# Attention's split of the maxima: two subtractions go from VectorE to GpSimd, with a full copy by ScalarE

## The chip, the core and the metric

The kernel runs on one core of a Trainium2 chip. The metric is the device time of one execution in microseconds, median of the runs. The core has TensorE (PE, matrix products), VectorE (DVE), ScalarE (ACT), GpSimd (POOL) and SyncE (SP, which here only issues DMAs). Each engine takes its instructions in the order in which they were written and waits on semaphores; data goes between them through SBUF and PSUM.

## The reference

The input is 4 images of 64x64 tokens with 128 channels. Layer 0 is a hybrid of convolutions and a state scan in four directions. Layer 1 is, after a norm, causal attention over 4096 tokens with 8 heads of 16 channels, and then a mixture of 8 experts of which 2 are taken. Only attention is touched here:

```python
x = _L0_conv_ref(x, ...)
t = _to_tokens(x)
t = t + _L1_attn_ref(_ln_t(t), L1_attn_w_attn, L1_attn_w_proj)
t = t + _L1_ffn_ref(_ln_t(t), ...)

att = jnp.einsum('bqhd,bkhd->bhqk', q, k) * scale
att = jnp.where(causal[None, None, :, :], att, -jnp.inf)
att = jax.nn.softmax(att, axis=-1)
out = jnp.einsum('bhqk,bkhd->bqhd', att, v).reshape(Bt, Tt, Ct)
```

## The kernel before

The program is a row of stages: scan (until about 4540 us), attention (4550 to 7615 us), experts (to the end). Attention goes over 8 units, each one image and one group of 4 heads. A unit has 8 query blocks of 512 tokens; block i goes over 4(i+1) tiles of 128 keys, so a unit has 144 steps (`PLACES`), each one tile of keys against one block of queries for the 4 heads, in two halves p of 2 heads. Blocks start at steps 0, 4, 12, 24, 40, 60, 84 and 112 (`STEPS`).

In each step TensorE writes two tiles of scores (L1502, 128 keys by 2x512 queries), ScalarE makes exponentials of them (L1603, `weigh`), and TensorE sums the values with them (L1550) into `ps_o`. The softmax subtracts each query's maximum, and that must be known before. So beside the steps runs a second line of work, about two items in a step, for blocks four ahead: TensorE computes scores the other way round (L1489, queries in rows), and VectorE takes the maxima (L1656, `maximum`). Both kinds of tiles share one ring of three PSUM slots in one order written out by hand (`RING_ORDER`): a slot goes to its next user when `weighed` or `maxed` of the user three places before is there (`free_slot`). `ring_order` halves the items of a step in early and late ones.

When the last item of a block is in, its set of maxima is finished: VectorE negates it (L1663, `negate_maxima`), TensorE turns it to 16 rows of 128 (L1558, `turn_maxima`, into the PSUM tile `ps_x`), and it is split in three float16 parts that become three more rows of the queries, so that the score product itself subtracts the maximum:

- `first_part` (ScalarE, L1616): `m_row[0]` is the turned set, rounded to float16
- `after_first_part` (VectorE, L1669): `m_rest` is the turned set minus `m_row[0]`, read from PSUM
- `second_part` (ScalarE, L1620): `m_row[1]` is `m_rest`, rounded
- `third_part` (VectorE, L1674): `m_row[2]` is `m_rest` minus `m_row[1]`
- `move_maxima` (SyncE, L1410 and L1413): stores the three parts to DRAM and loads them into the rows of `q_sb`

`TURN_STEPS` comes out as 20, 43, 70, 101, 105, 112, 124 and 139 for the eight sets of a unit. ScalarE makes the first part at the end of the step after, VectorE the rest two steps after, in the middle of its step, ScalarE the second part at the end of the third, VectorE the third part in the middle of the fourth. There are 64 such sets, and 4 more in a prologue (`PROLOGUE_ITEMS`, 4551 to 4652 us), which finds the maxima of the first unit's first 4 blocks before any step; there VectorE makes the rest and the third part right behind the negation of each set, before the maxima of the next block.

When a block's steps are over, ScalarE copies `ps_o` out (L1610). Four of its rows are the sums of the exponentials. `divide` on SyncE stores them, loads them with another layout (L1421), VectorE inverts them (L1680, `invert`), SyncE stores the inverse (L1423) and loads it to all rows (L1427), GpSimd multiplies (L1649), SyncE stores the result (L1430). The inversion of a block has a fixed step in VectorE's order (`INVERT_STEPS`): block 0's at step 15 of the unit, and then 23 (block 1), 33, 43 (block 3), 63, 87 and 115 (block 6); block 7's at step 7 of the next unit. On VectorE it stands between the early and the late items of its step. GpSimd does nothing else in attention. SyncE works block by block: loads for later, `move_maxima` of the sets that the block turns, then `divide`.

Of the kernel before, what the change touches and what calls it, by code (L numbers as in the profile page):

```python
# [27 lines left out]
P = 128  # L28
# [1290 lines left out]
def turned_in(x):  # L1319

    return [(k, j) for k, j in enumerate(TARGETS) if TURN_STEPS[k] == x]


def attention(nc, c, c16, d, q_parts, k_parts, k_ones, values, maxima, shares, attended):
# [5 lines left out]
    with ExitStack() as ctx:  # L1330
# [5 lines left out]
        v_sb = sb("v_sb", [P, GROUPS, TILES, P])  # L1336
        weights = sb("weights", [P, 2, PAIRS, SIDES, BANK])
        top, neg = sb("top", [P, SIDES, PAIRS, BLOCK_TILES, QBLOCKS]), sb("neg", [P, TOP])
        m_rest, m_row = sb("m_rest", [TOP, P]), sb("m_row", [TOP, PARTS, P], F16)
        o_sb, inverse, o_out = sb("o_sb", [P, 2, BANK]), sb("inverse", [P, BANK]), sb("o_out", [P, BANK])  # L1340
        sums, share = sb("sums", [P, SHARE]), sb("share", [P, SHARE])
        ring = [pb(f"ring{i}", SIDES * BANK) for i in range(RING_A)]
        ps_o, ps_x = pb("ps_o"), pb("ps_x")
        names = ("ones_loaded kv_loaded q_loaded scored weighed summed max_scored maxed negated turned "
                 "m_hi_done m_rest_done m_mid_done m_lo_done m_stored m_loaded o_copied sums_loaded inverted rows_stored inverse_loaded scaled o_stored").split()
        (ones_loaded, kv_loaded, q_loaded, scored, weighed, summed, max_scored, maxed, negated, turned,
         m_hi_done, m_rest_done, m_mid_done, m_lo_done, m_stored, m_loaded, o_copied, sums_loaded, inverted, rows_stored, inverse_loaded, scaled, o_stored) = map(sem, names)
        block = ctx.enter_context(nc.Block())
        PROLOGUE_ITEMS = [(m, j, kk, p, t) for m, (j, kk, p, t) in
                          enumerate((j, kk, p, t) for j in range(AHEAD) for kk in range(j + 1)  # L1350
# [119 lines left out]
        def _(pe):  # L1470
# [83 lines left out]

            def turn_maxima(number):
                pe.wait_ge(negated, number + 1)
                at_least(pe, m_rest_done, number)
                nc.tensor.transpose(ps_x[0:TOP, 0:P], neg[:, :], ident).then_inc(turned, 1)  # L1558

            pe.wait_ge(ones_loaded, ONES_COUNT)  # L1560
# [30 lines left out]
        @block.scalar  # L1591
        def _(act):
            unscale = DERIVED.of(d, "unscale")[:, 0:1]

            def weigh(u, r, x, p):
                off = off_of(x)
                act.wait_ge(scored, step(u, x) * 2 + (p + 1))
                if p == 0 and (u or x > 1):
                    act.wait_ge(summed, step(u, x) - 1)
                elif p == 0 and x == 0:  # L1600
                    at_least(act, summed, step(u, 0))
                place = (PLACE_OF["s", x or STEPS[QBLOCKS], p]) % RING_A
                nc.scalar.activation(weights[:, x % 2, p, :, off:BANK], ring[place][:, :].rearrange("p (e q) -> p e q", q=BANK)[:, :, off:BANK],  # L1603
                                     ACT.Exp, scale=unscale).then_inc(weighed, 1)

            def copy_out(u, r, i):

                act.wait_ge(summed, step(u, STEPS[i + 1]))
                at_least(act, scaled, block_of(u, i) - 1)
                nc.scalar.activation(o_sb[:, i % 2, :], ps_o[:, :], ACT.Copy).then_inc(o_copied, 1)  # L1610

            def first_part(number):

                act.wait_ge(turned, number + 1)
                at_least(act, m_stored, number * 16)
                nc.scalar.activation(m_row[:, 0, :], ps_x[0:TOP, 0:P], ACT.Copy, scale=1.0 / ONES).then_inc(m_hi_done, 1)  # L1616

            def second_part(number):
                act.wait_ge(m_rest_done, number + 1)
                nc.scalar.activation(m_row[:, 1, :], m_rest[:, :], ACT.Copy).then_inc(m_mid_done, 1)  # L1620

            for k in range(AHEAD):
                first_part(k)
                second_part(k)
            for b in range(IMAGES):
                for r in range(GROUPS):
                    u = b * GROUPS + r
                    for x, (i, y) in enumerate(PLACES):
                        weigh(u, r, x, 0)
                        if y == 0 and i:  # L1630
                            copy_out(u, r, i - 1)
                        elif y == 0 and u:
                            copy_out(u - 1, 1 - r, QBLOCKS - 1)
                        weigh(u, r, x, 1)
                        for k, _ in turned_in(x - 1):
                            first_part(target(u, k))
                        for k, _ in turned_in(x - 3):
                            second_part(target(u, k))
            copy_out(UNITS - 1, GROUPS - 1, QBLOCKS - 1)

        @block.gpsimd
        def _(pool):

            with pool.Fori(0, UNITS * QBLOCKS // 2) as pair:
                for i in range(2):
                    n = pair * 2 + i
                    pool.wait_ge(inverse_loaded, n * INVERSE_COUNT + INVERSE_COUNT)
                    pool.wait_ge(o_stored, n * 16)
                    nc.gpsimd.tensor_tensor(o_out[:, :], o_sb[:, i, :], inverse[:, :], ALU.mult).then_inc(scaled, 1)  # L1649

        @block.vector
        def _(dve):
            def maximum(slot, number, j, kk, p, t):
                width = (t + 1) * P if kk == j else BANK
                dve.wait_ge(max_scored, number + 1)
                nc.vector.reduce_max(top[:, :, p, t, kk], ring[slot][:, :].rearrange("p (e q) -> p e q", q=BANK)[:, :, 0:width],  # L1656
                                     AX.X).then_inc(maxed, 1)

            def negate_maxima(count, number, j):

                dve.wait_ge(maxed, count)
                at_least(dve, turned, number)
                nc.vector.tensor_reduce(neg[:, :], top[:, :, :, :, 0:j + 1].rearrange("p e h t k -> p (e h t) k"), AX.X, ALU.max,  # L1663
                                        negate=True).then_inc(negated, 1)

            def after_first_part(number):
                dve.wait_ge(m_hi_done, number + 1)
                at_least(dve, m_lo_done, number)
                nc.vector.scalar_tensor_tensor(out=m_rest[:, :], in0=ps_x[0:TOP, 0:P], scalar=1.0 / ONES, in1=m_row[:, 0, :],  # L1669
                                               op0=ALU.mult, op1=ALU.subtract).then_inc(m_rest_done, 1)  # L1670

            def third_part(number):
                dve.wait_ge(m_mid_done, number + 1)
                nc.vector.tensor_tensor(m_row[:, 2, :], m_rest[:, :], m_row[:, 1, :], ALU.subtract).then_inc(m_lo_done, 1)  # L1674

            def invert(n):

                dve.wait_ge(sums_loaded, n * 16 + 16)
                at_least(dve, rows_stored, n * 32)
                nc.vector.reciprocal(share[:, :], sums[:, :]).then_inc(inverted, 1)  # L1680

            def unit_maxima(u, items):
                for m, j, kk, p, t in items:
                    if kk == 0 and p == 0 and t == 0:
                        dve.wait_ge(negated, target(u, TARGETS.index(j)))
                    maximum(PLACE_OF["m", m] % RING_A, item(u, m), j, kk, p, t)
                    if kk == j and p == PAIRS - 1 and t == BLOCK_TILES - 1:
                        negate_maxima(item(u, m + 1), target(u, TARGETS.index(j)), j)

            for m, j, kk, p, t in PROLOGUE_ITEMS:  # L1690
                if kk == 0 and p == 0 and t == 0:
                    at_least(dve, negated, j)
                maximum(m % RING_A, m, j, kk, p, t)
                if kk == j and p == PAIRS - 1 and t == BLOCK_TILES - 1:
                    negate_maxima(m + 1, j, j)
                    after_first_part(j)
                    third_part(j)
            for b in range(IMAGES):
                for r in range(GROUPS):
                    u = b * GROUPS + r  # L1700
                    for x, (i, y) in enumerate(PLACES):
                        early, late = ring_order(x)
                        unit_maxima(u, early)
                        if x in INVERT_STEPS and (u or x != INVERT_STEPS[0]):
                            invert(block_of(u, INVERT_STEPS.index(x)) - 1)
                        for k, _ in turned_in(x - 2):
                            after_first_part(target(u, k))
                        for k, _ in turned_in(x - 4):
                            third_part(target(u, k))
                        unit_maxima(u, late)  # L1710
            invert(UNITS * QBLOCKS - 1)

# [382 lines left out]
```

## Time and profile before

| | us |
|---|---|
| median of 3 runs | 8143.56 |
| runs from, to | 8138.03, 8144.89 |
| the profiled execution, whole | 8137.17 |
| its span in the trace | 8135.4 |
| TensorE busy | 6962.9 |
| VectorE busy | 7060.6 |
| ScalarE busy | 5192.2 |
| GpSimd busy | 3763.8 |
| attention, from, to | 4550, 7615 |

Durations and starts below come from the one profiled execution. A group of instructions has a count, its total and its mean. A timeline gives start and duration in us, how many instructions were merged, and in square brackets the idle time before and what ended it. Busy times in a window are sums of durations; the granted clock is a share of TensorE's 2.4 GHz, so 0.50 is 1.2 GHz. GpSimd's durations are rough.

### The profile page before, as it was taken

To read this page: it belongs to the slowest core of one execution; us is meant where nothing else is said; L and a number is where in the kernel's file an instruction comes from. 1 tells how busy PE (TensorE), PEld (TensorE's weight loads), DVE (VectorE), ACT (ScalarE), POOL (GpSimd) and SP (SyncE) were. 2 spreads that over 40 slices of the span, in tenths; PEclk is the share of its full clock that TensorE was granted. 3 is DMA by queue.
4 is the path that set the end of the run, shared out by engine and by line. 5 is a ranking of instruction groups with operands and counts; after the bars stand their busy time and mean duration, and the time that the engine had idled before them with its cause. 6 is when DMAs were issued, how large, how long until landed. Compare 5 with 4: busy or idle time off the path is not lost. (4 is left out here: it accounts for less than half of the span.)

```text
span 8135.4 us, 139253 instructions
## 1 busy us (share of the span) xinstructions
PE 6962.9 (86%) x42272; PEld 2625.0 (32%) x42304; DVE 7060.6 (87%) x7044; ACT 5192.2 (64%) x7895; POOL 3763.8 (46%) x2654
## 2 busy tenths in 40 slices
PE   6768888888888888888856599999999999999777
PEld 2223333333333333333323223232222223222344
DVE  5549999999999999999956698989888898988688
ACT  3346666666666666666645288888888888888300
POOL 0019999999999999999922000000000000000266
PEclk9989999999999999999977699999999999999999
DMA  3336566656656666655666210110101010100122
GB/s 117 107 129 205 198 205 206 202 202 205 205 198 206 206 201 203 206 204 199 207 225 220 82 31 26 31 32 21 36 20 37 14 37 24 34 26 26 48 67 68
DMA packets 541493, 999.76 MB, mean 123 GB/s; under 512 B 87210, under 2 KB 315946, under 8 KB 540106
## 3 DMA queue, kind: packets, MB, share of 16 engines
q1 hardware_dynamic: 541148, 994.86, 36.9%
q8 instruction: 253, 4.15, 0.2%
q14 instruction: 92, 0.75, 0.0%
HBM read 837.33 MB, written 157.25 MB: 122 GB/s over the span
## 5 line engine op out<-in xcount | busy, mean ns | idle before, releaser
L1656 DVE TENSOR_REDUCE at_top<-at_ring 128x2 f32<-128x1024 f32 (+2 forms) x2384 | 2610.6, 1129 | 348.4 <-PE at_ring L1479 216.0
L1603 ACT ACTIVATE at_weights<-at_ring,d 128x1024 f32<-128x1024 f32 (+3 forms) x2304 | 2386.8, 1042 | 509.0 <-PE at_ring L1502 304.1
L923 DVE TENSOR_TENSOR_SCAN ss_h<-ss_ps_decay,ss_carry,ss_drive 128x1024 f32<-128x1024 f32 x1025 | 2408.5, 2350 | 95.0 <-POOL ss_drive L854 57.1
L854 POOL TENSOR_TENSOR ss_drive<-ss_b_sb,ss_dx 128x1024 f32<-128x1024 f32 x1027 | 2420.2, 2357 | 0.1
L769 ACT ACTIVATE ss_ps_decay<-ss_delta,d 128x512 f32 (+1 forms) x2053 | 1399.0, 682 | 1071.8 <-DVE ss_h L923 1071.8
L620 PE MATMUL ss_ps_y<-ss_hc,c 128*128 128x512 f32 x4104 | 1988.8, 599 | 105.8 <-POOL ss_hc L886 105.8
L1649 POOL TENSOR_TENSOR at_o_out<-at_o_sb,at_inverse 128x512 f32<-128x512 f32 x64 | 81.4, 1272 | 3117.8 <-DMA at_inverse<-shares 3117.8
L1550 PE MATMUL at_ps_o<-at_weights,at_v_sb 128*32 128x256 f32 (+2 forms) x16896 | 1368.2, 396 | 14.8 <-ACT at_weights L1603 14.0
L932 DVE TENSOR_TENSOR ss_hc<-ss_h,ss_ps_c 128x832 f32<-128x832 f32 x1025 | 1046.9, 1021 | 41.2
L1489 PE MATMUL at_ring<-at_k_sb,at_q_sb 48*128 48x512 f16 (+3 forms) x4768 | 903.8, 377 | 173.2 <-DVE at_top L1656 47.5
L620 PEld LDWEIGHTS ss_ps_y<-ss_hc,c 128*128 128x128 f32 x4104 | 757.5, 189 | 852.6 <-issue 382.5
L1502 PE MATMUL at_ring<-at_q_sb,at_k_sb 51*128 51x512 f16 (+3 forms) x4612 | 867.0, 373 | 62.1 <-DVE at_top L1656 56.3
L608 PE MATMUL ss_ps_c<-ss_bc,c 96*128 (+1 forms) x2052 | 618.1, 382 | 281.7 <-DVE ss_hc L932 281.1
L886 POOL TENSOR_TENSOR ss_hc<-ss_h,ss_c_sb 128x192 f32<-128x192 f32 x1025 | 608.9, 594 | 250.9 <-PE ss_ps_y L620 179.6
L1502 PEld LDWEIGHTS at_ring<-at_q_sb,at_k_sb 51*128 51x128 f16 x4612 | 221.3, 92 | 1003.2 <-DVE at_top L1656 551.2
L1550 PEld LDWEIGHTS at_ps_o<-at_weights,at_v_sb 128*32 128x32 f32 x16896 | 334.1, 108 | 480.0 <-issue 393.4
L608 PEld LDWEIGHTS ss_ps_c<-ss_bc,c 96*128 96x128 bf16 x2052 | 153.1, 97 | 991.0 <-DVE ss_hc L932 808.8
L1489 PEld LDWEIGHTS at_ring<-at_k_sb,at_q_sb 48*128 48x128 f16 x4768 | 231.8, 94 | 603.5 <-ACT at_weights L1603 418.5
L1815 PE MATMUL ex_ps_e<-w,ex_xn_ch 128*128 128x512 f32 x512 | 266.7, 603 | 54.8 <-DVE ex_product L1959 53.0
L1479 PE MATMUL at_ring<-c 64*128 64x128 bf16 x4232 | 294.3, 219 | 0.0
L1870 POOL TENSOR_TENSOR ex_half<-ex_product 128x512 f32<-128x512 f32 x128 | 162.2, 1267 | 183.1 <-DVE ex_product L1959 183.1
L889 POOL MEMSET ss_carry<- 128x32 f32 x1 | 0.1, 125 | 500.8 <-POOLq L209 500.8
(208 smaller groups left out, 6409.9 us busy)
## 6 DMA issues: line engine op xcount, KB each, us to landing
ss_b_sb<-b_rows SPq DMA_DIRECT2D x1031, 512.0 KB, 3.7
ss_c_sb<-b_rows SPq DMA_DIRECT2D x1028, 96.0 KB, 3.4
ss_x_in<-scan_in SPq DMA_DIRECT2D x66, 512.0 KB, 4.7
scan_in<-cf_dir SPq DMA_DIRECT2D x16, 2048.0 KB, 11.6
scan_out<-ss_y_sb SPq DMA_DIRECT2D x64, 512.0 KB, 4.7
cb_y<-scan_out SPq DMA_DIRECT2D x16, 2048.0 KB, 12.6
ex_att<-attended SPq DMA_DIRECT2D x68, 256.0 KB, 2.8
at_v_sb<-values SPq DMA_DIRECT2D x65, 256.0 KB, 2.9
```

The costliest lines, as they stand in the source:

```text
L608: last = nc.tensor.matmul(ps_c[:, i * BANK:(i + 1) * BANK], select[:, n * P:(n + 1) * P], bc[:, ds(half(q) + i * BANK, BANK)], start=True, ...
L620: nc.tensor.matmul(ps_y[:, bank(i)], ident, hc[:, n % KEPT, bank(i)], start=False, stop=(n == STATES - 1)).then_inc(summed, 1)
L769: nc.scalar.activation(ps_decay[:, at:at + BANK], delta[:, ds(half(q) + i * BANK, BANK)], ACT.Exp, scale=neg_a[:, ds(direction(q) * STATES ...
L854: nc.gpsimd.tensor_tensor(drive[:, n % RING, :], b_sb[:, n % RING, :], dx[:, ds(half(q), STEP)], ALU.mult).then_inc(driven, 1)
L886: nc.gpsimd.tensor_tensor(hc[:, n % KEPT, DVE_SHARE:STEP], h[:, n % KEPT, DVE_SHARE:STEP], c_sb[:, n % RING, :], ALU.mult).then_inc(share_ ...
L923: nc.vector.tensor_tensor_scan(h[:, n % KEPT, :], decay_of(n), drive[:, n % RING, :], initial=carry[:, ds(((q % SCAN_CHUNKS + SCAN_CHUNKS ...
L932: nc.vector.tensor_tensor(hc[:, n % KEPT, 0:DVE_SHARE], h[:, n % KEPT, 0:DVE_SHARE], ps_c[:, 0:DVE_SHARE], ALU.mult).then_inc(multiplied, 1)
L1489: last = nc.tensor.matmul(outs[e], q_sb[rows, j, p, t * P:(t + 1) * P], k_sb[rows, r, p, kk * BANK:kk * BANK + width], start=True, stop=no ...
L1502: last = nc.tensor.matmul(outs[e], k_sb[rows, r, p, y * P:(y + 1) * P], q_sb[rows, i, p, off:BANK], start=True, stop=not diag)
L1550: last = nc.tensor.matmul(ps_o[h * SLOT:(h + 1) * SLOT, first:end], v_sb[:, r, y, h * SLOT:(h + 1) * SLOT], weights[:, x % 2, h // 2, h % ...
L1603: nc.scalar.activation(weights[:, x % 2, p, :, off:BANK], ring[place][:, :].rearrange("p (e q) -> p e q", q=BANK)[:, :, off:BANK], ACT.Exp ...
L1656: nc.vector.reduce_max(top[:, :, p, t, kk], ring[slot][:, :].rearrange("p (e q) -> p e q", q=BANK)[:, :, 0:width], AX.X).then_inc(maxed, 1)
```

## The change

The two subtractions leave VectorE's queue for GpSimd's. GpSimd has no instruction here that reads PSUM, so ScalarE, right behind the first part, makes a second, full float32 copy `m_all` of the turned set in SBUF, and GpSimd subtracts from that. A semaphore `m_all_done` is new. TensorE's next turning waits for first part and copy of the set before instead of for the rest, as these are now what reads `ps_x`. On ScalarE the steps of first and second part stay; the copy waits in addition for the rest of the set before. On GpSimd the loop in register form becomes a written-out one: for each block it makes rest and third part of the sets that the block turns, and then the scaling of that block (`scale_block`), which waits as before for the inverse.

```diff
             def turn_maxima(number):
                 pe.wait_ge(negated, number + 1)
-                at_least(pe, m_rest_done, number)
+                at_least(pe, m_hi_done, number)
+                at_least(pe, m_all_done, number)
                 nc.tensor.transpose(ps_x[0:TOP, 0:P], neg[:, :], ident).then_inc(turned, 1)
...
                 nc.scalar.activation(m_row[:, 0, :], ps_x[0:TOP, 0:P], ACT.Copy, scale=1.0 / ONES).then_inc(m_hi_done, 1)
+                at_least(act, m_rest_done, number)
+                nc.scalar.activation(m_all[:, :], ps_x[0:TOP, 0:P], ACT.Copy, scale=1.0 / ONES).then_inc(m_all_done, 1)
...
-            with pool.Fori(0, UNITS * QBLOCKS // 2) as pair:
-                for i in range(2):
-                    n = pair * 2 + i
-                    pool.wait_ge(inverse_loaded, n * INVERSE_COUNT + INVERSE_COUNT)
-                    pool.wait_ge(o_stored, n * 16)
-                    nc.gpsimd.tensor_tensor(o_out[:, :], o_sb[:, i, :], inverse[:, :], ALU.mult).then_inc(scaled, 1)
+            def rest_of_first(number):
+                pool.wait_ge(m_hi_done, number + 1)
+                pool.wait_ge(m_all_done, number + 1)
+                at_least(pool, m_lo_done, number)
+                nc.gpsimd.tensor_tensor(m_rest[:, :], m_all[:, :], m_row[:, 0, :], ALU.subtract).then_inc(m_rest_done, 1)
+
+            def third_part(number):
+                pool.wait_ge(m_mid_done, number + 1)
+                at_least(pool, m_stored, number * 16)
+                nc.gpsimd.tensor_tensor(m_row[:, 2, :], m_rest[:, :], m_row[:, 1, :], ALU.subtract).then_inc(m_lo_done, 1)
+
+            def scale_block(n):
+                pool.wait_ge(inverse_loaded, n * INVERSE_COUNT + INVERSE_COUNT)
+                at_least(pool, o_stored, n * 16)
+                nc.gpsimd.tensor_tensor(o_out[:, :], o_sb[:, n % 2, :], inverse[:, :], ALU.mult).then_inc(scaled, 1)
+
+            for k in range(AHEAD):
+                rest_of_first(k)
+                third_part(k)
+            for u in range(UNITS):
+                for i in range(QBLOCKS):
+                    for x in range(STEPS[i], STEPS[i + 1]):
+                        for k, _ in turned_in(x):
+                            rest_of_first(target(u, k))
+                            third_part(target(u, k))
+                    scale_block(block_of(u, i))
...
-            def after_first_part(number):
-                dve.wait_ge(m_hi_done, number + 1)
-                at_least(dve, m_lo_done, number)
-                nc.vector.scalar_tensor_tensor(out=m_rest[:, :], in0=ps_x[0:TOP, 0:P], scalar=1.0 / ONES, in1=m_row[:, 0, :],
-                                               op0=ALU.mult, op1=ALU.subtract).then_inc(m_rest_done, 1)
-
-            def third_part(number):
-                dve.wait_ge(m_mid_done, number + 1)
-                nc.vector.tensor_tensor(m_row[:, 2, :], m_rest[:, :], m_row[:, 1, :], ALU.subtract).then_inc(m_lo_done, 1)
-
...
-                    after_first_part(j)
-                    third_part(j)
...
-                        for k, _ in turned_in(x - 2):
-                            after_first_part(target(u, k))
-                        for k, _ in turned_in(x - 4):
-                            third_part(target(u, k))
```

## Rows read from the trace of the kernel before

**Rows 1.** Windows: busy us and count of each engine, granted clock, DMA share, GB/s.

```profile
4652.00:7600.00 2948.00, 2757.24 (x30258) 877.97 (x30258) 2571.83 (x2559) 2425.61 (x2495) 80.14 (x63) 0.98 0.10 28
...
5085.00:5100.00 15.00, 13.64 (x136) 3.86 (x134) 14.73 (x16) 12.71 (x13) 1.27 (x1) 1.00 0.28 75
...
5285.00:5305.00 20.00, 18.67 (x239) 6.77 (x231) 16.00 (x21) 15.87 (x19) 0.00 (x0) 1.00 0.01 3
```

**Rows 2.** The page's part 5, the maxima: busy us, mean ns, idle before.

```profile
L1656 DVE TENSOR_REDUCE at_top<-at_ring 128x2 f32<-128x1024 f32 (+2 forms) x2384 | 2610.6, 1129 | 348.4 <-PE at_ring L1479 216.0
```

**Rows 3.** Lines L1616 and L1669: durations in ns (min/median/max), first and last start.

```profile
L1616 ACT ACTIVATE at_m_row<-at_ps_x x68: 250/250/268, 4559.3 to 7594.6; 16x128 f16<-16x128 f32 x68
...
L1669 DVE SCALAR_TENSOR_TENSOR at_m_rest<-at_ps_x,at_m_row x68: 268/269/279, 4559.6 to 7594.9; 16x128 f32<-16x128 f32 x68
```

**Rows 4.** Timeline of VectorE in unit 1 around step 23: start, duration, line.

```profile
5082.91 0.27 DVE L1669 SCALAR_TENSOR_TENSOR at_m_rest<-at_ps_x,at_m_row 16x128 f32<-16x128 f32 x1
5083.11 2.33 DVE L1656 TENSOR_REDUCE at_top<-at_ring 128x2 f32<-128x1024 f32 x2
5085.38 0.23 DVE L1680 RECIPROCAL at_share<-at_sums 128x16 f32<-128x16 f32 x1
```

**Rows 5.** Timeline of VectorE in the prologue.

```profile
4558.67 0.18 DVE L1663 TENSOR_REDUCE at_neg<-at_top 128x16 f32<-128x16 f32 x1
...
4560.49 14.97 DVE L1656 TENSOR_REDUCE at_top<-at_ring 128x2 f32<-128x1024 f32 x16
4575.50 0.19 DVE L1663 TENSOR_REDUCE at_neg<-at_top 128x16 f32<-128x32 f32 x1
...
4590.61 24.03 DVE L1656 TENSOR_REDUCE at_top<-at_ring 128x2 f32<-128x1024 f32 x24
```

**Rows 6.** Timeline of SyncE's DMA issues in the prologue.

```profile
4550.25 14.25 SPq L1403 DMA_DIRECT2D at_q_sb<-q_parts  x18
...
4587.81 0.42 SPq L1410 DMA_DIRECT2D maxima<-at_m_row  x1
```

**Rows 7.** Timeline of ScalarE at the end of the prologue.

```profile
4651.14 2.89 ACT L1603 ACTIVATE at_weights<-at_ring,d 128x1024 f32<-128x1024 f32 x3
```

**Rows 8.** Timeline of ScalarE: at low clock, then second parts (L1620) and full-clock exponentials.

```profile
4668.42 1.11 ACT L1603 ACTIVATE at_weights<-at_ring,d 128x1024 f32<-128x1024 f32 x1 [0.87 <-PE at_ring L1502]
...
4714.09 0.31 ACT L1620 ACTIVATE at_m_row<-at_m_rest 16x128 f16<-16x128 f32 x1 [0.30 <-DVE at_m_rest L1669]
...
5083.22 0.31 ACT L1620 ACTIVATE at_m_row<-at_m_rest 16x128 f16<-16x128 f32 x1 [0.30 <-DVE at_m_rest L1669]
...
5089.96 2.22 ACT L1603 ACTIVATE at_weights<-at_ring,d 128x1024 f32<-128x1024 f32 x2 [0.27 <-PE at_ring L1502]
...
5142.10 0.29 ACT L1620 ACTIVATE at_m_row<-at_m_rest 16x128 f16<-16x128 f32 x1
...
7529.78 0.29 ACT L1620 ACTIVATE at_m_row<-at_m_rest 16x128 f16<-16x128 f32 x1
```

**Rows 9.** Groups of GpSimd by shape: busy us, mean ns, idle before.

```profile
L886 POOL TENSOR_TENSOR ss_hc<-ss_h,ss_c_sb 128x192 f32<-128x192 f32 x1025 | 608.9, 594 | 250.9 <-PE ss_ps_y L620 179.6 <-DVE ss_h L923 50.6 <-POOL ss_dx L873 20.8
...
L1876 POOL TENSOR_TENSOR ex_mixed<-ex_quarter 128x128 f32<-128x128 f32 x128 | 58.6, 458 | 10.0
```

**Rows 10.** Timeline of GpSimd: the scalings beside those second parts.

```profile
4721.38 1.27 POOL L1649 TENSOR_TENSOR at_o_out<-at_o_sb,at_inverse 128x512 f32<-128x512 f32 x1 [18.74 <-DMA at_inverse<-shares]
...
5090.50 1.27 POOL L1649 TENSOR_TENSOR at_o_out<-at_o_sb,at_inverse 128x512 f32<-128x512 f32 x1 [18.77 <-DMA at_inverse<-shares]
...
5141.49 1.27 POOL L1649 TENSOR_TENSOR at_o_out<-at_o_sb,at_inverse 128x512 f32<-128x512 f32 x1 [22.83 <-DMA at_inverse<-shares]
...
7536.70 1.27 POOL L1649 TENSOR_TENSOR at_o_out<-at_o_sb,at_inverse 128x512 f32<-128x512 f32 x1 [72.17 <-DMA at_inverse<-shares]
```

**Rows 11.** Windows of 4 us at the end of attention and of the prologue.

```profile
7604.00:7608.00 4.00, 0.00 (x0) 0.00 (x0) 0.25 (x1) 0.00 (x0) 0.00 (x0) 0.50 0.13 22
4652.00:4656.00 4.00, 3.63 (x32) 1.24 (x32) 1.58 (x2) 2.81 (x4) 0.00 (x0) 0.50 0.14 32
```

More of the change, by code:

```diff
@@ L1338, in attention @@
         top, neg = sb("top", [P, SIDES, PAIRS, BLOCK_TILES, QBLOCKS]), sb("neg", [P, TOP])
-        m_rest, m_row = sb("m_rest", [TOP, P]), sb("m_row", [TOP, PARTS, P], F16)
+        m_all, m_rest, m_row = sb("m_all", [TOP, P]), sb("m_rest", [TOP, P]), sb("m_row", [TOP, PARTS, P], F16)
         o_sb, inverse, o_out = sb("o_sb", [P, 2, BANK]), sb("inverse", [P, BANK]), sb("o_out", [P, BANK])
@@ L1344, in attention @@
         names = ("ones_loaded kv_loaded q_loaded scored weighed summed max_scored maxed negated turned "
-                 "m_hi_done m_rest_done m_mid_done m_lo_done m_stored m_loaded o_copied sums_loaded inverted rows_stored inverse_loaded scaled o_stored").split()
+                 "m_all_done m_hi_done m_rest_done m_mid_done m_lo_done m_stored m_loaded o_copied sums_loaded inverted rows_stored inverse_loaded scaled o_stored").split()
         (ones_loaded, kv_loaded, q_loaded, scored, weighed, summed, max_scored, maxed, negated, turned,
-         m_hi_done, m_rest_done, m_mid_done, m_lo_done, m_stored, m_loaded, o_copied, sums_loaded, inverted, rows_stored, inverse_loaded, scaled, o_stored) = map(sem, names)
+         m_all_done, m_hi_done, m_rest_done, m_mid_done, m_lo_done, m_stored, m_loaded, o_copied, sums_loaded, inverted, rows_stored, inverse_loaded, scaled, o_stored) = map(sem, names)
         block = ctx.enter_context(nc.Block())
```

## The prediction

> **What bounds the kernel now.** I read the windows of the attention stage first. From 4652 to 7600 us TensorE is busy 2757 of 2948 us, VectorE 2572, ScalarE 2426 and GpSimd 80 [rows 1]. No engine has much to spare but GpSimd, and in the stretches with full key blocks VectorE is the tightest: 14.73 of the 15 us from 5085 us; where diagonal tiles come, as from 5285 us, it is busy 16.0 of 20 and TensorE 18.7 [rows 1]. Its work is 2384 maxima of 1.13 us on average [rows 2]; ScalarE's is the exponentials, 1.11 us each at full width [rows 8]. The three engines are tied together by the three ring slots: a slot goes to its next user only when ScalarE has weighed it or VectorE has taken its maximum. So what holds any one of them for longer than about a step of 2.5 us holds all three. That makes the second question more important than the load: which waits stand in each engine's queue, and behind what. For this I read the timelines of ScalarE, VectorE, SyncE and GpSimd at the places where a set of maxima is turned and split.
>
> **What is removed.** Two VectorE instructions per set, 68 sets, 269 and 270 ns each [rows 3] (the first of the two stands there). In a full stretch the next instruction starts 0.20 us after such a one started (5082.91 to 5083.11 us), so that is what one costs there [rows 4]. By where they stand, about 9 of the 16 in a unit fall in full stretches and the rest where VectorE waits for TensorE anyway: 9 x 0.20 x 8 units = 14 us won. Bounds: nothing, and all 128 of them at 0.27 us, 35 us.
>
> In the prologue VectorE stands still behind its own split, four times. After the first set it ends the negation at 4558.85 us and starts the next maximum only at 4560.49, 1.64 us later; after the second, from 4575.69 to 4590.61 us, 14.92 us, since ScalarE's first part waits for the store of the first set, which SyncE issues only at 4587.81, behind its loads of Q; after the third 1.64 us again [rows 5, 6]. With the subtractions on GpSimd nothing in VectorE's queue waits for ScalarE: SyncE had issued the loads of the next two blocks' queries by 4564.5 us [rows 6], so TensorE has what it needs. So these 18.2 us go. What is late next is the fourth set, whose chain (first part, rest, second part) still stands ahead of the first exponential at 4651.14 us [rows 7]. It grows by the copy and by the slower subtraction, some 0.4 us. Prologue: -18 us.
>
> **What is added.** ScalarE copies the whole 16x128 tile a second time: priced as the first part, 0.25 us, 64 times in the units, 16 us in all [rows 3]. ScalarE has idle time in almost every step (0.27 us before the exponentials at 5089.96 us, [rows 8]), so I charge a third, 5 us; bounds 0 and 16. The GpSimd subtraction isn't in the trace at 16 partitions. Nearest row: tensor_tensor of 128x128 float32, 458 ns [rows 9]. Below I bound it by VectorE's 0.27 us, above by the 0.59 us of a GpSimd row with 192 columns [rows 9], and take 0.46, as the number of columns is the same.
>
> **What is moved, and what it now stands behind.** GpSimd works its queue in order. The new code puts a set's two subtractions in the block in which it is turned, and the scaling of the block before stands ahead of them. The sets are turned at steps 20, 43, 70, 101, 105, 112, 124 and 139 of 144. ScalarE makes the second part three steps later, and its wait for the rest stands ahead of all later exponentials. The scaling waits for the inverse, which VectorE makes at fixed steps: block 1's at 23, block 3's at 43, block 6's at 115. Thus for the sets of steps 20 and 112 the wait of ScalarE and the inversion on which it now hangs fall into the same step. Neither is in a circle, since VectorE's inversion needs only the early tile of that step.
>
> In rows: in unit 1 ScalarE makes the second part at 5083.22 us and goes straight on with the next exponential [rows 8]. VectorE inverts block 1 at 5085.38 [rows 4], SyncE stores the inverse and loads it back to all rows, and GpSimd scales from 5090.50 to 5091.77 [rows 10]. Only then may it subtract. From the second part's old start to the scaling's end that is 8.55 us. In the 16 cases of the 8 units it is 8.56 (the first, 4714.09 to 4722.65) to 8.19 (the last, 7529.78 to 7537.97), at least 8.16 and at most 9.77, 8.71 on average [rows 8, 10]. With 0.46 us for the subtraction and 0.10 for two hand-overs it is 9.27; the inversion comes 0.20 earlier, since the rest has left VectorE's queue just ahead of it.
>
> Does it lie beside other work? While ScalarE waits, the next exponential is not made, so the slot for the late maximum of this step isn't free; TensorE can't fill it, VectorE has nothing after its inversion, and the weighted sum of the next step has no weights. Before, VectorE took that late maximum right behind the inversion [rows 4], though its tile could be there some 0.4 us sooner (an exponential of 1.11 us and two score products after 5083.5); of that slack I count 0.2 us as cover. So 9.27 - 0.20 - 0.2 = 8.9 us each, 16 x 8.9 = 142 us.
>
> The granted clock adds to it. TensorE stops at about 7601 us at the end of attention, and from 7604 to 7608 us the granted clock is 0.50 [rows 11]; a hold is twice as long. When full work starts again at about 4652 us the clock is 0.50 (1.2 GHz) up to 4656 [rows 11], so I count 4 us. In the stretch around 4668 us, where the clock is down too, exponentials follow at 1.98 us (0.87 idle, 1.11 busy) against 1.25 (0.27 idle and 2.22 busy for two) at 2.4 GHz [rows 8]: 0.37 us lost per us, 1.5 us per hold, 24 us in all. Bounds: nothing, and 3 us each, 48.
>
> The Trainium skill (TensorE: Matmul & The Clock Gate, HAM oscillation) says the same of waits that come again and again: each lets the clock fall and the next burst starts slow. By it the clock term stays; a hold without a fall would leave the forecast 24 us lower.
>
> The set of step 43: second part at 5142.10, scaling from 5141.49 to 5142.76 us in unit 1 [rows 8, 10]. Scaling's end less second part is 0.96 us on average over the 8 units (0.65 to 1.83), 1.5 with the subtraction; about half is idle time that ScalarE has: 8 x 0.8 = 6 us. At the other five sets of a unit the scaling ahead ended 16 us or more before the second part, so GpSimd is ready, and the subtraction (0.46 + a hand-over) has ended before ScalarE comes two steps later. The third parts gate only the store of the maxima, which SyncE reaches behind its loads anyway; the later store of the held sets is in time for a block that starts tens of us later. Scalings aren't delayed: the sets ahead of each are finished blocks before.
>
> **Sum** against the profiled run: 142 + 24 + 6 + 5 - 14 - 18 = +145 us. The profiled execution took 8137.2 us, so 8282; the median of the runs lies 6.4 us above it: 8289 us.
>
> **Rivals.** (1) Relief only: the holds hang in the shadow of other work and the time falls by what leaves VectorE: -14 - 18 + 5, so about 8117 us. For it: VectorE is 98% busy in full stretches. Against: it needs ScalarE to be 9 us ahead of its users, and three slots allow about one step, 2.5 us. It turns into a loss as soon as a hold costs over 1.7 us (27/16). 3%. The Trainium skill (Perfetto Trace Analysis, Optimizing Scalar/DVE Operations) has the rule that goes this way: where VectorE is saturated, moving work to ScalarE or GpSimd may pay. The rows agree on the saturation; by that rule the change wins, and by the queue it doesn't.
> (2) Half caught up: after a hold the engines run faster than before, out of idle time (TensorE's 191 us and ScalarE's 522 us in the stage). The gain is 71 us against my sum: 8218 us. For it: the diagonal stretches have idle time on VectorE. Against: right after both holds come full stretches, where VectorE is at 98%, and later in diagonal stretches TensorE is the tight one. 10%.
> (3) Holds with a clock that falls twice: after the start at 4652 us it rose and was down again around 4668, as the pace of the exponentials there shows [rows 8]. Another 3 us per hold, 48: 8337 us. Against: that second fall came in a stretch of diagonal tiles. 8%.
> (4) The gains and a hold that is mostly covered cancel out, 8143: 2%.
>
> **How the numbers follow.** My sum: 77%, with a range of its own from 8247 to 8331 (clock -24 or +24, the slack at a hold down to -13, relief -21 or +14, copies -5 or +11, the subtraction's size 4 either way, added as independent terms). To hold the time 8 times in 10 the range reaches a little toward (2) and (3): 8238 to 8335. A measurement of this kernel can't tell less than 0.2%, 16 us, from no change. Faster by more: 3%, rival 1. Within: 2%, rival 4. Slower: 95%, the rest.
>
> **What the profile after would show.** ScalarE's second part waits for a GpSimd subtraction 16 times, some 8 to 10 us each, two per unit, just behind the scalings of blocks 1 and 6; all engines idle there but for SyncE's chain; the granted clock at 0.50 behind each. VectorE's 14 us gap after 4575 us is gone and the first exponential comes about 18 us earlier. A GpSimd subtraction of 16x128 takes 0.3 to 0.6 us. I'd be wrong if the holds are there and the unit period (now 369 us from unit 0 to 1, [rows 8]) grows by much less than 16 us, which would be rival 2, or if no second part waits.

## The result and the profile after

The changed kernel took 8309.74 us (median; 8301.02 to 8313.51) against 8144.23 us of the kernel before, measured beside it: 165.5 us slower. The ratio on record is 1.0208, 95% interval 1.0195 to 1.0221; the quotient of these two medians is 1.0203, within that interval. The forecast was 8289 with a range from 8238 to 8335. The profiled executions differ by more, 8310.5 us of span against 8135.4, 175 us.

The page of the changed kernel, engines and the largest groups of attention. VectorE's group of maxima is the one of [rows 2]: the busy time is the same to 0.2 us, the idle time ahead of it has gone from 348.4 to 606.6 us.

```profile
span 8310.5 us, 139291 instructions
PE 7012.0 (84%) x42304; PEld 2625.7 (32%) x42304; DVE 7040.2 (85%) x6908; ACT 5198.4 (63%) x7963; POOL 3816.0 (46%) x2790
...
L1678 DVE TENSOR_REDUCE at_top<-at_ring 128x2 f32<-128x1024 f32 (+2 forms) x2384 | 2610.8, 1130 | 606.6 <-PE at_ring L1489 315.9
...
L1650 POOL TENSOR_TENSOR at_m_rest<-at_m_all,at_m_row 16x128 f32<-16x128 f32 x68 | 28.4, 417 | 1100.6 <-ACT at_m_all L1619 753.6
```

The list of waits in attention, who waited for what, in total, how often and at longest:

```profile
DVE at_top L1678 <- PE at_ring L1489: 315.9, 251, 9.9
...
PE at_ring L1489 <- ACT at_weights L1604: 184.7, 121, 8.8
ACT at_m_row L1623 <- POOL at_m_rest L1650: 151.4, 28, 9.1
```

Read from the bottom: ScalarE's second part waits for the subtraction on GpSimd, 28 times, 151.4 us. 4 of the 28 are the prologue's (2.3 us together), 8 the sets of step 43 (9.6 us) and 16 the sets of steps 20 and 112 (139.4 us). Because of it TensorE waits up to 8.8 us for an exponential, and VectorE up to 9.9 us for a tile.

One hold in the timelines, unit 1, step 23 (the place of [rows 4] and of the second part at 5083.22 us in [rows 8]). ScalarE:

```profile
5087.02 0.25 ACT L1619 ACTIVATE at_m_all<-at_ps_x 16x128 f32<-16x128 f32 x1
...
5100.07 0.31 ACT L1623 ACTIVATE at_m_row<-at_m_rest 16x128 f16<-16x128 f32 x1 [9.01 <-POOL at_m_rest L1650]
5100.28 1.09 ACT L1604 ACTIVATE at_weights<-at_ring,d 128x1024 f32<-128x1024 f32 x1
...
5105.10 1.11 ACT L1604 ACTIVATE at_weights<-at_ring,d 128x1024 f32<-128x1024 f32 x1 [1.26 <-PE at_ring L1502]
```

GpSimd, and then VectorE, from its inversion on:

```profile
5098.40 1.26 POOL L1660 TENSOR_TENSOR at_o_out<-at_o_sb,at_inverse 128x512 f32<-128x512 f32 x1 [18.76 <-DMA at_inverse<-shares]
5099.62 0.42 POOL L1650 TENSOR_TENSOR at_m_rest<-at_m_all,at_m_row 16x128 f32<-16x128 f32 x1
```

```profile
5093.32 0.24 DVE L1692 RECIPROCAL at_share<-at_sums 128x16 f32<-128x16 f32 x1
5102.08 1.23 DVE L1678 TENSOR_REDUCE at_top<-at_ring 128x2 f32<-128x1024 f32 x1 [8.52 <-PE at_ring L1489]
5103.55 1.23 DVE L1678 TENSOR_REDUCE at_top<-at_ring 128x2 f32<-128x1024 f32 x1 [0.25 <-PE at_ring L1489]
5105.53 1.23 DVE L1678 TENSOR_REDUCE at_top<-at_ring 128x2 f32<-128x1024 f32 x1 [0.75 <-PE at_ring L1489]
5107.15 1.23 DVE L1678 TENSOR_REDUCE at_top<-at_ring 128x2 f32<-128x1024 f32 x1 [0.40 <-PE at_ring L1489]
```

The subtraction, 0.42 us of work, starts only when the scaling has ended, though the copy that it reads had been there since 5087.27 us, 12.4 us before. VectorE stands still for 8.52 us and then goes on with short gaps. These belong to the granted clock; windows over the same place (length, busy us of PE, PEld, DVE, ACT, POOL, clock, DMA share, GB/s):

```profile
5086.00:5100.00 14.00, 5.89 (x74) 1.91 (x70) 7.36 (x8) 3.33 (x7) 1.60 (x2) 0.87 0.17 47
5100.00:5106.00 6.00, 4.13 (x26) 0.77 (x26) 2.93 (x3) 4.67 (x6) 0.45 (x2) 0.50 0.38 103
5106.00:5120.00 14.00, 13.24 (x134) 3.71 (x126) 13.24 (x12) 11.34 (x12) 0.00 (x0) 0.98 0.09 27
```

The clock falls within the hold and the first 6 us of work behind it are done at 1.2 GHz, as foreseen by [rows 11]. In the 12 us behind the second part the clock is at 0.50 for 6.2 us or more at each of the 16 places, 7.5 us on average. The unit period, which the prediction named as a sign, grew from 369 us (unit 0 to 1) to 392.

And VectorE in the prologue, the place of [rows 5]: the gap of 14.9 us is gone, but 1.09 us stay behind each of the first three negations, since TensorE's next scores stand behind the turning, which waits for that negation. From the first maximum to the first exponential of attention it takes 84.05 us instead of 98.54, 14.5 less.

```profile
4575.83 0.19 DVE L1685 TENSOR_REDUCE at_neg<-at_top 128x16 f32<-128x32 f32 x1
4577.10 24.04 DVE L1678 TENSOR_REDUCE at_top<-at_ring 128x2 f32<-128x1024 f32 x24 [1.09 <-PE at_ring L1489]
```

### The profile page after: what moved, and what is told of

Read it like the earlier page. It is cut to its first block and busy times, and to the rows that moved or that the text cites. A ratio compares the mean times of both kernels' runs of the same rounds, so it can differ in the third digit from the quotient of the medians.

```text
span 8310.5 us, 139291 instructions
## 1 busy us (share of the span) xinstructions
PE 7012.0 (84%) x42304; PEld 2625.7 (32%) x42304; DVE 7040.2 (85%) x6908; ACT 5198.4 (63%) x7963; POOL 3816.0 (46%) x2790
## 5 line engine op out<-in xcount | busy, mean ns | idle before, releaser
L1678 DVE TENSOR_REDUCE at_top<-at_ring 128x2 f32<-128x1024 f32 (+2 forms) x2384 | 2610.8, 1130 | 606.6 <-PE at_ring L1489 315.9
L1550 PE MATMUL at_ps_o<-at_weights,at_v_sb 128*32 128x256 f32 (+2 forms) x16896 | 1398.5, 404 | 14.7 <-ACT at_weights L1604 14.0
L1650 POOL TENSOR_TENSOR at_m_rest<-at_m_all,at_m_row 16x128 f32<-16x128 f32 x68 | 28.4, 417 | 1100.6 <-ACT at_m_all L1619 753.6
L608 PEld LDWEIGHTS ss_ps_c<-ss_bc,c 96*128 96x128 bf16 x2052 | 153.1, 97 | 991.1 <-DVE ss_hc L932 808.5
```

Source lines behind the costliest of these rows:

```text
L608: last = nc.tensor.matmul(ps_c[:, i * BANK:(i + 1) * BANK], select[:, n * P:(n + 1) * P], bc[:, ds(half(q) + i * BANK, BANK)], start=True, ...
L1550: last = nc.tensor.matmul(ps_o[h * SLOT:(h + 1) * SLOT, first:end], v_sb[:, r, y, h * SLOT:(h + 1) * SLOT], weights[:, x % 2, h // 2, h % ...
```

## The experiments

The theory to test: the loss is ScalarE's wait for a subtraction that stands behind a scaling in GpSimd's queue (queue theory), and the clock that falls in it. The rival: the loss comes from the load, 68 more copies on ScalarE and slower subtractions in a ring without slack (load theory).

**The change with another order on GpSimd (e1).**

```diff
+            HELD = {STEPS[2]: 20, STEPS[4]: 43, STEPS[7]: 112}
             for u in range(UNITS):
                 for i in range(QBLOCKS):
                     for x in range(STEPS[i], STEPS[i + 1]):
                         for k, _ in turned_in(x):
                             rest_of_first(target(u, k))
                             third_part(target(u, k))
+                            if x in HELD.values():
+                                scale_block(block_of(u, i - 1))
-                    scale_block(block_of(u, i))
+                    if STEPS[i + 1] not in HELD:
+                        scale_block(block_of(u, i))
```

> The changed kernel with one thing other: on GpSimd the scalings of blocks 1, 3 and 6 stand behind the rest and third part of the sets of steps 20, 43 and 112 instead of ahead of them; all else of the change stays. Queue theory (the loss is the wait of ScalarE for a subtraction that stands behind a scaling, and the clock that falls in it): no gap of over 0.5 us ahead of ScalarE's second part in the units, and what is left is the prologue (-14.5 us, as the trace of the changed kernel has it), the relief of VectorE (-14) and the copies (+5): 8120 us, between 8105 and 8135. Load theory (the loss comes from ScalarE's 68 more copies and the slower subtractions in a tight ring): it stays near 8310 us.

Measured: 8112.7 us against 8137.16, ratio 0.9967 (0.9955 to 0.9979). The line of the second part in its trace: only the prologue's four waits are left, and every engine runs as many instructions as in the changed kernel.

```profile
L1623 ACT ACTIVATE at_m_row<-at_m_rest x68: 292/292/309, 4558.5 to 7579.2; 16x128 f16<-16x128 f32 x68
its engine sat idle before it (us, times) until:
  POOL at_m_rest L1650: 2.3, 4
```

So the load theory falls: with the same instructions, three of eight scalings moved in one queue, the change is 24.5 us faster than the kernel before instead of 165 slower. It also has the lowest median of this study.

**The holds alone, in the kernel before (e2).**

```diff
                         for k, _ in turned_in(x - 3):
+                            if x - 3 in (20, 112):
+                                act.wait_ge(scaled, block_of(u, 1 if x == 23 else 6) + 1)
                             second_part(target(u, k))
```

> The kernel before with nothing moved, but ScalarE waits ahead of the second part of the sets of steps 20 and 112 until GpSimd has scaled block 1 and block 6: the holds alone, 16 of them. Queue theory: 16 gaps of 8.2 to 9.1 us (scaling's end less the old start of the second part, 8.7 on average, the inversion perhaps a little sooner), 138 us, and what the changed kernel's time leaves for the clock, some 40 us (165 - 139 of the holds - 7 of step 43's set + 14.5 prologue + 9 relief less copies): 8320 us, between 8290 and 8335. Load theory: the ring makes up for most of a hold, under 8200 us.

Measured: 8314.08 us, ratio 1.0221 (1.0207 to 1.0235), 177 us slower than the 8137.16 us of the kernel before, which ran beside it and beside e1, e4 and e5. The wait in its trace:

```profile
ACT at_m_row L1620 <- POOL at_o_out L1651: 136.8, 16, 9.1
```

The holds are enough for the whole loss, without copies and with both subtractions on VectorE. They cost more than their 136.8 us; the rest is dealt with below.

**The prologue alone (e4).** The kernel before, VectorE's split of a set moved behind the maxima of the next block.

```diff
                 if kk == j and p == PAIRS - 1 and t == BLOCK_TILES - 1:
+                    if j:
+                        after_first_part(j - 1)
+                        third_part(j - 1)
                     negate_maxima(m + 1, j, j)
-                    after_first_part(j)
-                    third_part(j)
+            after_first_part(AHEAD - 1)
+            third_part(AHEAD - 1)
```

> The kernel before, but in the prologue VectorE makes a set's rest and third part behind the maxima of the next block, just ahead of the next negation, instead of right behind its own negation (the last set's stay where they are). No GpSimd, no copies. Both theories: the first exponential comes about 14 us sooner, 8130 us. If the prologue's gain were hidden behind loads of the first unit, 8144.

Measured: 8123.06 against 8137.16 us, ratio 0.9981 (0.9972 to 0.9990), 14.1 us faster (the interval is 8 to 23 us). In its trace the prologue is 11.9 us shorter (86.68 us from the first maximum to the first exponential), 2.6 us less than in the changed kernel, as VectorE still has three pairs of subtractions there. So most of the prologue's gain needs neither GpSimd nor copies, and it reaches the end.

**The copies alone (e5).**

```diff
                 nc.scalar.activation(m_row[:, 0, :], ps_x[0:TOP, 0:P], ACT.Copy, scale=1.0 / ONES).then_inc(m_hi_done, 1)
+                nc.scalar.activation(m_all[:, :], ps_x[0:TOP, 0:P], ACT.Copy, scale=1.0 / ONES).then_inc(m_all_done, 1)
...
                 dve.wait_ge(m_hi_done, number + 1)
+                dve.wait_ge(m_all_done, number + 1)
```

> The kernel before with the 68 full copies by ScalarE added (VectorE waits for them, and still subtracts from PSUM itself; the copy is used by nothing). Queue theory: a third of 16 us in the units, 8149 us, between 8144 and 8162. Load theory: over 8200 us, since a copy delays the exponentials of a ring without slack.

Measured: 8148.07 us, ratio 1.0015 (1.0006 to 1.0024), 10.9 us slower. The interval is 5 to 20 us, so it doesn't tell a third of the 68 x 0.25 us (5 us) from all of it (17 us). With e1 and e4 it gives VectorE's relief, by difference: -24.5 + 14.1 - 10.9 = -21 us. As each of the three is known to some 7 to 10 us, this says no more of the relief than that it is some 7 to 35 us.

**One hold per unit instead of two (e3).** As e1, with `HELD = {STEPS[7]: 112}`.

> The changed kernel with the scaling of block 6 alone moved behind the set of step 112; the sets of steps 20 and 43 stay behind their scalings. Half of the 16 holds remain. Queue theory, holds add up one by one: 8 gaps of 8.4 us go (67 us) and half of the clock's part (about 20): 8137 + 165 - 87 = 8215 us, between 8200 and 8230. If the holds weren't independent (a second one covered by catching up after the first), much less than half would go.

Measured: 8231.01 us, ratio 1.0116 (1.0101 to 1.0131), just outside what was expected. Some 75 us are won (1.0208 - 1.0116 of 8137, give or take 16 us), where 87 were expected. In its trace the gaps ahead of the second part sum to 82.9 us, 66 less than in the changed kernel's. Holds add up: what is won is not less than the gaps that went, so none of them was made up for by the work behind it.

**The inversion of block 6 two steps sooner (e8).**

```diff
-INVERT_STEPS = [...] + [STEPS[i] + 3 for i in range(4, QBLOCKS)]
+INVERT_STEPS = [...] + [STEPS[i] + 3 for i in range(4, QBLOCKS - 1)] + [STEPS[QBLOCKS - 1] + 1]
```

> The changed kernel with VectorE's inversion of block 6 at step 113 instead of 115, two steps of 2.5 us sooner; order on GpSimd unchanged. Queue theory, the hold runs from the inversion through SyncE's two DMAs and the scaling: the 8 gaps of step 115 shrink from 8.4 us to about 3.4, 40 us: 8262 us, and 8240 if the shorter hold also spares the clock its fall. If the hold had another cause (the subtraction itself, a slow hand-over to GpSimd), 8302.

Measured: 8284.87 us, ratio 1.0184 (1.0169 to 1.0200), 20 us faster than the change and not 40. The two intervals overlap, so the 20 us are uncertain by some 16. One of its shorter holds:

```profile
6904.29 0.31 ACT L1623 ACTIVATE at_m_row<-at_m_rest 16x128 f16<-16x128 f32 x1 [3.39 <-POOL at_m_rest L1650]
```

The eight gaps shrink with the earlier inversion to 3.4 to 5.6 us each, by 33 us in all; 40 were expected. The medians follow by two thirds of the 33.

**TensorE kept busy in the holds (e7).**

```diff
                         unit_scores(u, r, x + 1, 1)
+                        if x in (23, 115):
+                            pe.wait_ge(m_all_done, target(u, 0 if x == 23 else 5) + 1)
+                            for _ in range(18):
+                                nc.tensor.matmul(ps_x[:, 256:512], ident, weights[:, x % 2, 0, 0, 0:256], start=True, stop=True)
                         unit_max_scores(u, r, late)
```

> The changed kernel with 18 products of no use (128x256 float32, about 0.4 us each at 2.4 GHz, into unused columns of the turned set's bank) on TensorE in each of the 16 holds, ahead of the late score products that wait there. They fill most of the hold and end before it. The holds stay as long. Theory that some 40 us of the loss are the granted clock: it stays at 1.00 through the holds and the time falls by about 40: 8262 us, between 8250 and 8275. Theory that the clock costs nothing since the ring waits for ScalarE and VectorE behind a hold anyway: 8302 us or more.

Measured: 8289.95 us, ratio 1.0188 (1.0173 to 1.0204): a gain of 16 us whose interval overlaps that of the change, so the time settles nothing. Windows behind the hold of unit 1, and TensorE in the same place:

```profile
5091.00:5100.00 9.00, 8.67 (x46) 6.90 (x45) 1.72 (x3) 0.70 (x2) 1.96 (x3) 1.00 0.17 39
5100.00:5106.00 6.00, 4.47 (x30) 0.88 (x30) 3.68 (x3) 4.19 (x5) 0.10 (x1) 0.72 0.29 85
```

```profile
5091.80 8.04 PE L1592 MATMUL at_ps_x<-at_weights,c 128*128 128x256 f32 x36
5100.66 0.39 PE L1489 MATMUL at_ring<-at_k_sb,at_q_sb 48*128 48x512 f16 x2 [0.82 <-ACT at_weights L1608]
...
5102.14 0.39 PE L1489 MATMUL at_ring<-at_k_sb,at_q_sb 48*128 48x512 f16 x2 [0.87 <-ACT at_weights L1608]
```

The clock stays at 1.00 in the hold, but falls behind it, after two lulls of 0.82 and 0.87 us in which TensorE waits for the first two exponentials. It does so at 8 of the 16 places, for 3.4 us each. That is only part of why so little was won: the low-clock work (defined with the account below) fell from 94 to 26 us at the holds, but rose from 129 to 165 in the rest of attention. Why it rose is not known. The traced execution was also the slowest of the four, 8306.22 us, the others 8288.4 to 8290.28.

**Kept busier (e10), beside the change once more (e11).** 20 such products in the hold, and 2 more ahead of the early score product of the step behind it.

> As the kernel kept busy with 18 products of no use in a hold, where the clock did not fall in the hold but just behind it, in two lulls of 0.8 us each. Now 20 such products in the hold and 2 more in the second lull. If the clock's part behind the holds is real (16 holds, about 5.5 us of work each at 1.2 GHz, 0.37 us lost per us: 33 us), it stays at 1.00 behind most holds and the ratio to the kernel before falls to 1.0165 from the 1.0208 of the changed kernel. If the clock costs nothing there, 1.020 or, by the time of the products, more.

> The changed kernel as it is, on the same chip and in the same rounds as the kernel kept busier, so that the two can be set against each other: 1.0208 within 0.0015.

Measured: 8284.24 us, ratio 1.0185 (1.0172 to 1.0199), against 8305.59 us, 1.0206 (1.0192 to 1.0220), for the change: 21 us, though the gaps ahead of the second part are as long as ever (156.8 us). The intervals overlap a little, but the two ran side by side and their five executions each lie apart, 8281.65 to 8291.75 against 8298.61 to 8315.27. So the clock does cost time here. The size is less sure: -113 us of low-clock work would be 42 us by the account below; that the products themselves cost the difference was not measured. The 6 us behind the hold of unit 1, and TensorE there:

```profile
5090.00:5096.00 6.00, 4.74 (x40) 1.61 (x42) 3.58 (x3) 5.37 (x7) 0.51 (x2) 1.00 0.35 100
```

```profile
5081.43 8.90 PE L1557 MATMUL at_ps_x<-at_weights,c 128*128 128x256 f32 x40
5091.48 0.39 PE L1489 MATMUL at_ring<-at_k_sb,at_q_sb 48*128 48x512 f16 x2 [1.16 <-ACT at_weights L1613]
...
5092.02 1.13 PE L1557 MATMUL at_ps_x<-at_weights,c 128*128 128x256 f32 x4
```

**A version without the copies (e9).** The kernel before with only the third part on GpSimd, ahead of the scalings as in e1; the rest on VectorE from PSUM, and in the prologue ahead of the next negation.

```diff
+            HELD = {STEPS[2]: 20, STEPS[4]: 43, STEPS[7]: 112}
...
+                        for k, _ in turned_in(x):
+                            third_part(target(u, k))
+                            if x in HELD.values():
+                                scale_block(block_of(u, i - 1))
```

> A version meant to be the fastest: the kernel before, with only the third part on GpSimd (ahead of the scalings of blocks 1, 3 and 6), the rest still on VectorE from PSUM, so no full copies; in the prologue the rest stands ahead of the next negation. Prologue 14 us, half of VectorE's relief (21 us by the first four runs, so 10), no copies: 8113 us, like the split with the scaling behind it (8112.7); under it if the copies are dearer than the rest on VectorE.

Measured: 8120.62 us, ratio 0.9981 (0.9972 to 0.9990). The interval overlaps that of e1 at one end, and the median lies 8 us above: no gain is seen from leaving out the copies once the rest is back on VectorE, and e1 keeps the lowest median.

**The account of holds and clock.** For each kernel I took the time from the first to the last exponential of attention, the sum of the gaps ahead of the second parts, and from windows of 2 us the time at 1.2 GHz, each weighed by TensorE's busy share in it (low-clock work). At 0.37 us lost per us of it, the prediction's price, about one remainder should be left for all of them. Each line is one execution:

| kernel | attention | gaps | low-clock work | attention - gaps - 0.37 x work |
|---|---|---|---|---|
| before | 2949.0 | 2.4 | 88 | 2914 |
| change | 3138.9 | 149.1 | 224 | 2907 |
| e1 split first | 2946.0 | 0 | 95 | 2911 |
| e2 holds alone | 3126.3 | 136.8 | 207 | 2913 |
| e3 one hold | 3058.6 | 82.9 | 190 | 2905 |
| e4 prologue alone | 2956.9 | 2.4 | 106 | 2915 |
| e5 copies alone | 2960.6 | 2.4 | 107 | 2919 |
| e7 kept busy | 3135.7 | 153.1 | 194 | 2911 |
| e8 inversion sooner | 3115.8 | 116.2 | 250 | 2907 |
| e10 kept busier | 3115.4 | 154.5 | 111 | 2920 |
| e11 change again | 3142.2 | 149.8 | 230 | 2907 |

The attention times differ by up to 196 us, the remainders by 15. From before to the change: 147 us of gaps, (224 - 88) x 0.37 = 50 us of clock, -7 us of the rest. The 50 us are an estimate. What is left of the time without its gaps, set against the low-clock work, gives 0.39 us per us from e1 to e2 (43.5 us for 112) and 0.26 from e10 to the change (29 us for 113); by these prices the clock's part is 53 or 35 us. The gaps weigh about three to four times as much either way. It also tells why e8 won little: its gaps fell by 33 us, but its low-clock work rose by 26, 10 us lost again. And e3: its gaps fell by 66 us, its low-clock work only by 34, 13 us where I had counted 20 for the clock. In e5, 19 us more low-clock work than in the kernel before make 7 us; the remainder alone is 5 us higher, so this trace doesn't say either that the copies cost more than the 5 us that were forecast.

## Why the prediction came out as it did

The sign, the mechanism and the place of the holds were as forecast, and the time lay inside the range, 20.7 us above the forecast of 8289. That nearness is in part luck. Set against the profiled executions, as the sum was made, the change cost 175 us and not 145. The forecast came nearer because 6.4 us were added for a median above the profiled execution (later medians of the kernel before were 8135.65 to 8137.16), while the changed kernel's median lay 3.8 us below its profiled one. The sum's own range was not added up as stated: as independent terms the deviations make 35 us down and 30 up, 8254 to 8319, where the prediction has 8247 to 8331. The measured time lies inside either. By steps:

- **The holds**, 16 x 8.9 = 142 us: 139.4 us of gaps in the trace, 8.3 to 9.1 us each, and VectorE's gap of 8.52 us in unit 1. The chain of inversion, two DMAs, scaling and subtraction was as read; e1 takes it away and e2 makes it alone. The GpSimd subtraction was put at 0.46 us and took 0.42.
- **The clock**, 1.5 us per hold, 24 us: the term of the sum that was too small. By the account it is 50 us, and 35 at the lowest price that the pairs of runs give. Two things were missed. Behind a hold the clock was low for 7.5 us on average, not 4, with 5.9 us of TensorE's work in and behind it (94 us in all, where the kernel before has 13); and it was low more often elsewhere too, 129 us of low-clock work against 76 (0.5 to 0.9 in windows of 4 us at the ends of later blocks of the unit, where the tiles are diagonal and the kernel before mostly shows 1.00), of which the prediction's sum had nothing. The bound of 48 us for this term was about reached. Rival 3 named a second fall for each hold, by a mechanism it didn't have quite right: the further falls come at the diagonal stretches tens of us later, and they are worth some 20 us (53 x 0.37), not 48.
- **Step 43's set**, 6 us: gaps of 9.6 us.
- **The prologue**, -18 us: too large, -14.5 us in the trace. The step that failed is that a whole gap goes; of each, 1.09 us stays, three times 3.3 us, since TensorE's next scores wait behind the turning. That was to be seen in the order of TensorE's queue: `turn_maxima` stands ahead of the next block's scores.
- **The relief of VectorE**, -14 us, and **the copies**, +5 us: not settled. The differences give -21 and +10.9, with intervals that hold the forecasts too, and together they come out much the same: -9 by forecast, -10 by the differences, -7 by the account. The relief was not measured by itself. In the trace of the kernel before, VectorE began its next instruction within 0.26 us of the start of 95 of the 128 subtractions in the units, where the prediction counted 72; at its 0.20 us each that would be 19 us.
- **Rival 1** (relief only, 8117 us) fell for the change, and its sum was near when the mechanism was let free: e1 took 8112.7. There the rule of the Trainium skill (Perfetto Trace Analysis, Optimizing Scalar/DVE Operations), that moving work away from a saturated VectorE may pay, agrees with e1: 0.33% faster, 24.5 us. Some 14.5 us of that is the prologue, where VectorE no longer waits for ScalarE; the other 10 us are the relief less the copies. **Rival 2** (half caught up) fell by e3, by the account and by the unit period.
- The other rule of the Trainium skill (TensorE: Matmul & The Clock Gate, HAM oscillation), that each of a row of waits lets the clock fall, agrees with the trace: 0.50 in the 6 us behind the hold. With TensorE kept busy through it and once more behind it (e10), the clock stayed at 1.00 and the time fell by 21 us, with the holds as long as before.

## What to carry to other kernels

A small operation given to an idle engine isn't done when its inputs are there but when that engine's queue gets to it: before moving it, list what will stand ahead of it in the new queue and what that waits for, and compare this with when the result is wanted. Where such a wait comes into the queue of an engine that feeds a tight ring, its length counts in full, and TensorE's low clock behind it comes on top (a quarter to a third as much here, by estimate). Here the place of three scalings per unit in one queue made some 195 us of difference.

## What the runs showed of the hardware that was not expected

- The clock falls away from the holds too, and in most of the kernels with holds more often than in the kernel before. Counting what lies within 12 us behind a hold or in it apart, the kernel before has 13 us of low-clock work there and 76 elsewhere, the change 94 and 129, e2 102 and 105, e7 26 and 165, and e10 none and 111 (rounded, from windows of 2 us). So filling in the holds (e10) took away all of it there and little of it elsewhere. That the holds bring on the falls elsewhere is not shown: e2 has all the holds and yet only 105 elsewhere, kernels without holds have 88 to 107 us in all, and one execution of each was traced.
- Filling the hold wasn't enough: in e7 two lulls of under 1 us behind 8 us of full work were followed by a fall to 0.72 on average over 6 us. In e10 two products (1.13 us together) in the second lull, and two more in the hold, avoided it at all 16 places, though a first lull of 1.16 us stayed.
- A GpSimd subtraction on 16 partitions took 417 ns, an addition on 128 partitions with as many columns 458 [rows 9].
